# Seven block products for the gate of the last feed-forward, and the lookup masks written by ScalarE

**Profiler page.** How to read it: one execution, slowest core, us unless ns; L and a number is a source line. 1 busy time by engine, 2 the same in 40 slices (tenths; PEclk the granted TensorE clock), 3 DMA queues, 4 the chain that set the end, 5 groups by cost and what they waited for, 6 DMA issues and landing times.

```text
span 3604.5 us, 42611 instructions
## 1 busy us (share of the span) xinstructions
PE 3481.1 (97%) x15612; PEld 2248.5 (62%) x15640; DVE 2054.9 (57%) x3475; ACT 1107.6 (31%) x2019; POOL 1113.3 (31%) x1144
## 2 busy tenths in 40 slices
PE   7999999999999999989999889999999998999997
PEld 5665667666766776665666656665665664555554
DVE  6784444444444444455666778744464336888865
ACT  2443322222222222211111134434343334444420
POOL 4555443434334443421222345510011001121211
PEclk9999999999999999999999999999999999999999
DMA  5001000000000000010000000021010101111101
GB/s 186 30 1 41 1 30 1 30 1 30 1 30 30 1 30 1 12 39 12 12 24 13 30 26 13 1 50 37 18 37 21 43 1 35 36 36 47 35 18 47
DMA packets 88362, 97.86 MB, mean 27 GB/s; under 512 B 24384, under 2 KB 62656, under 8 KB 87520
## 3 DMA queue, kind: packets, MB, share of 16 engines
q1 hardware_dynamic: 88160, 95.14, 8.5%
HBM read 90.94 MB, written 4.19 MB: 26 GB/s over the span
## 4 chain that ended last, share of the span: by engine, by line
PE 90%; DVE 6%; issue 2%; ACT 1%; POOL 1%; DMA 0%; SPq 0%; DVEq 0%; POOLq 0%; another core or an unknown queue 0%; ACTq 0%
PE pp L1709 42%; PE ou L1865 11%; PE ou L1709 6%; PE sc L1709 5%; PE ou L1946 5%; PE ou L1977 5%; PE sc L1791 3%; PE tr L1809 3%; PE ou L1826 2%; PE ou L1844 2%; PE sc L1798 1%; PE sc L1780 1%; DVE small L1506 1%; PE sc L1910 1%; PE tr L1879 1%
## 5 line engine op out<-in xcount | busy, mean ns | idle before, releaser
L1709 PE MATMUL pp<-HT,W 128*128 128x512 f32 (+1 forms) x3840 | 1301.0, 491 | 22.1 <-DMA HT<-x_T 13.9
L1709 PEld LDWEIGHTS pp<-HT,W 128*128 128x128 f32 x3840 | 626.9, 192 | 567.4 <-issue 561.5
L1029 POOL TENSOR_TENSOR E<-E,small 128x512 f32<-128x512 f32 x256 | 264.3, 1053 | 1078.0 <-DVE small L1399 1078.0
L1001 POOL TENSOR_TENSOR SW<-SW,AUX 128x512 f32<-128x512 f32 x160 | 203.7, 1273 | 382.1 <-ACT SW L1139 382.0
L1138 ACT ACTIVATE SW<-pp 64x512 f32<-64x512 f32 x160 | 94.9, 593 | 657.1 <-PE pp L1709 657.0
L1709 PE MATMUL ou<-W,OT 128*128 128x512 f32 x640 | 285.4, 593 | 0.6 <-ACT OT L1290 0.6
L1144 ACT ACTIVATE E<-E 128x512 f32<-128x512 f32 x256 | 160.2, 629 | 376.8 <-DVE E L1508 375.5
L1448 DVE TENSOR_TENSOR QT<-pp,AUX 128x512 f32<-128x512 f32 x128 | 88.2, 689 | 304.7 <-ACT SW L1139 304.7
L1709 PEld LDWEIGHTS pp<-W,HT 128*128 128x128 f32 x1792 | 234.2, 191 | 16.3 <-issue 15.8
L1709 PE MATMUL pp<-W,HT 128*128 128x128 f32 (+1 forms) x1792 | 237.8, 290 | 0.0
L1506 DVE TENSOR_REDUCE small<-sc 128x8 f32<-128x512 f32 (+1 forms) x256 | 176.0, 687 | 91.7 <-PE sc L1780 45.9
(11 more groups left out here) (189 smaller groups left out, 5210.9 us busy)
## 6 DMA issues: line engine op xcount, KB each, us to landing
W<-cross_q SPq DMA_DIRECT2D x8, 1024.0 KB, 5.5
W<-cross_o SPq DMA_DIRECT2D x8, 1024.0 KB, 8.4
W<-cross_q SPq DMA_DIRECT2D x8, 768.0 KB, 4.8
W<-cross_o SPq DMA_DIRECT2D x8, 768.0 KB, 7.3
HT<-x_T SPq DMA_DIRECT2D x4, 1024.0 KB, 11.7
X<-x_tok SPq DMA_DIRECT2D x4, 1024.0 KB, 15.3
HT<-ctx_T SPq DMA_DIRECT2D x4, 1024.0 KB, 15.7
HT<-ctx_T SPq DMA_DIRECT2D x16, 256.0 KB, 4.9
```

What stands on the lines that cost most here:

```text
L1001: pool.tensor_tensor(sw3, sw3, sinv, ALU.mult).then_inc(s_swsin, 1)
L1029: pool.tensor_tensor(e3, e3, rinv[:, n % 4, 0:blocks].unsqueeze(2).to_broadcast([P, blocks, 512 // blocks]), ALU.mult).then_inc(s_prob, 1)
L1709: ins = pe.matmul(ps, lhsT, rhs, start=i == 0, stop=i == len(pairs) - 1)
```

**Old kernel.**

| What | Before |
|---|---|
| median of 3 runs (lowest to highest) | 3605.12 us (3600.23 to 3606.32) |
| profiled execution: its own time / span | 3606.36 us / 3604.5 us |
| busy: TensorE matmul | 3481.1 us (97%) |
| busy: VectorE | 2054.9 us (57%) |
| busy: ScalarE | 1107.6 us (31%) |
| busy: GpSimd | 1113.3 us (31%) |
| chain that ended last: TensorE / VectorE | 90% / 6% |
| matmuls in the program | 15612 |

**Task.**

```python
def dequant_nf4(q, absmax, shape):
    w = NF4_CODE[q.reshape(-1)]
    w = w.reshape(-1, 64) * absmax[:, None]
    return w.reshape(shape)
...
Wg = dequant_nf4(gate_q, gate_absmax, (M, HD))      # M = 1792, HD = 512
Wu = dequant_nf4(up_q, up_absmax, (M, HD))
Wd = dequant_nf4(down_q, down_absmax, (HD, M))
g = jnp.einsum('bsh,mh->bsm', x, Wg)
u = jnp.einsum('bsh,mh->bsm', x, Wu)
h = jax.nn.silu(g) * u
return jnp.einsum('bsm,hm->bsh', h, Wd)
```

**Change tried.** The gate of a task, a product of 256 x 512 by 512 x 512, is cut into quarters and computed as seven products of sums of quarters (Strassen's way, Winograd's form) in place of eight. GpSimd makes the sums of the gate weights once per set and those of the input once per group. The products use the `pp` ring one bank each; three of them accumulate on the product two places before. ScalarE copies product 0 out and applies SiLU to the first finished quarter, VectorE adds the others into SBUF in five additions, and ScalarE applies SiLU to the remaining three quarters in one instruction. The two halves of up become steps of their own, GU, after the gate. In the dequantising, the mask of a pair is now max(0, code + 1 - 2k), written by ScalarE into one of two buffers; VectorE only picks.

```diff
@@ -487,9 +487,17 @@
                 task.n = self.g1s
                 self.g1s += 1
                 task.ou_before = self.count("ou")
-                task.gate = self.use("pp", ("act",), 2)
+                task.gate = []
                 task.up = self.use("sc", ("dve",), 2)
-            self.add("G1", task=task, part=part)
+            s = self.add("G1", task=task, part=part)
+            s.gate = []
+            for k in range(2 * part, min(2 * part + 2, 7)):
+                s.gate += self.use("pp", ("act",) if k in (0, 2) else ("dve",), 1)
+            task.gate += s.gate
+
+        def up(task, c):
+
+            self.add("GU", task=task, part=c)
...
@@ -501,6 +509,8 @@
 
         for part in range(4):
             g1(tasks[0], part)
+        for c in range(2):
+            up(tasks[0], c)
         for i, task in enumerate(tasks):
             following = tasks[i + 1] if i + 1 < len(tasks) else None
             if following:
@@ -510,7 +520,11 @@
             for part in range(3):
                 if following:
                     g1(following, part + 1)
+                if following and part == 2:
+                    up(following, 0)
                 g2(task, part)
+            if following:
+                up(following, 1)
             self.finish_norm()
         g2(tasks[-1], 3)
...
+        silu_flat = PTf.rearrange("p (r n) -> p r n", r=2)
+        gate_held_first = SUMf[:, 3072:3584].rearrange("p (r n) -> p r n", r=2)
...
+        dq_masks = [VBf[:, 512:1024].bitcast(BF16), W[:, 3072:3584].bitcast(BF16)]
         dq_odd = KR[:, 1024:1536].bitcast(U16)
...
+        def dq_mask(n):
+
+            return dq_masks[n % 2 if n >= early_pairs else 0]
 
...
             return wslot(wset)[:, 2048:3072].rearrange("p (k n) -> p k n", k=4)
+
+        def gate_sums_of(sub):
+
+            buf = W[:, 8192:9216] if sub % 2 else KR[:, 0:1024]
+            return buf.rearrange("p (k c n) -> p k c n", k=4, c=2)
+
+        def block_sums(group):
+
+            area = paired[:, :, group * GB:(group + 1) * GB, 0, :].rearrange("p k (c b) s -> p k c b s", c=2)
+            return [area[:, k] for k in range(4)]
+
+        def last_blocks(group):
+
+            at = group * GB
+            return [paired[:, 2 * r:2 * r + 2, at + h:at + h + 4, 1, :] for r in range(2) for h in (0, 4)]
+
+        def by_quarter(w):
+
+            return [w[:, 2 * r:2 * r + 2, c * P:(c + 1) * P] for c in range(2) for r in range(2)]
 
         def held_of(group):
 
...
@@ -1072,6 +1117,37 @@
                     pool.tensor_tensor(t[:, 1, :], t[:, 0, :], a11, ALU.subtract).then_inc(s_hsum, 1)
                     pool.wait_ge(s_hsum, 4 * task.n + 3)
                     pool.tensor_tensor(t[:, 3, :], a12, t[:, 1, :], ALU.subtract).then_inc(s_hsum, 1)
+                if st.kind == "LNT" and st.stage == 4:
+                    b11, b12, b21, b22 = last_blocks(st.group)
+                    t = block_sums(st.group)
+                    pool.wait_ge(by_act["tr"], st.tr[-1].act)
+                    pool.tensor_tensor(t[0], b12, b11, ALU.subtract).then_inc(s_bsum, 1)
+                    pool.wait_ge(s_bsum, 4 * st.group + 1)
+                    pool.tensor_tensor(t[1], b22, t[0], ALU.subtract).then_inc(s_bsum, 1)
+                    pool.tensor_tensor(t[2], b22, b12, ALU.subtract).then_inc(s_bsum, 1)
+                    pool.wait_ge(s_bsum, 4 * st.group + 2)
+                    pool.tensor_tensor(t[3], b21, t[1], ALU.subtract).then_inc(s_bsum, 1)
+                sums_ahead = None
+                if st.kind == "D" and st.task is cross_tasks[-1] and st.tiles[0] == 0:
+                    sums_ahead = 0
+                    pool.wait_ge(full["sc"], st.sc_before)
+                if st.kind == "G1" and st.part == 0 and st.task.group == GROUPS - 1 and st.task.sub + 1 < FSETS:
+                    sums_ahead = st.task.sub + 1
+                    if sums_ahead == 1:
+                        pool.wait_ge(full["ou"], plan.set_done[n_sets - 1])
+                    else:
+                        pool.wait_ge(full["pp"], gate_tasks[GROUPS * (sums_ahead - 1) - 1].gate[-1].n + 1)
+                if sums_ahead is not None:
+                    sub = sums_ahead
+                    a11, a12, a21, a22 = by_quarter(dq[sub % 3][:, 0:1024].rearrange("p (c n) -> p c n", c=KC))
+                    t = gate_sums_of(sub)
+                    pool.wait_ge(s_dqd, 3 * sub + 1)
+                    pool.tensor_tensor(t[:, 0], a21, a22, ALU.add).then_inc(s_gwsum, 1)
+                    pool.wait_ge(s_gwsum, 4 * sub + 1)
+                    pool.tensor_tensor(t[:, 1], t[:, 0], a11, ALU.subtract).then_inc(s_gwsum, 1)
+                    pool.tensor_tensor(t[:, 2], a11, a21, ALU.subtract).then_inc(s_gwsum, 1)
+                    pool.wait_ge(s_gwsum, 4 * sub + 2)
+                    pool.tensor_tensor(t[:, 3], a12, t[:, 1], ALU.subtract).then_inc(s_gwsum, 1)
                 if st.kind == "G1" and st.part == 0 and st.task.group == 0:
                     task = st.task
...
@@ -1088,7 +1164,7 @@
                     pool.tensor_tensor(t[:, 1, :], b22, t[:, 0, :], ALU.subtract).then_inc(s_dsum, 1)
                     pool.wait_ge(s_dsum, 4 * task.sub + 3)
                     pool.tensor_tensor(t[:, 3, :], b21, t[:, 1, :], ALU.subtract).then_inc(s_dsum, 1)
-                if st.kind == "G1" and st.part == 3:
+                if st.kind == "GU" and st.part == 1:
                     task = st.task
                     h = hgate[:, task.n % 2]
                     a11, a21, a12, a22 = (h[:, c, n:n + 256] for c in range(2) for n in (0, 256))
...
-                        act.wait_ge(s_pick, n - 1)
+                        act.wait_ge(s_pick, n - 2 if n >= early_pairs + 3 else n - 1)
                     dst = dq_pair(n)
                 act.activation(dst, dq_odd, ACT.Identity, bias=even_code[:, k:k + 1],
                                scale=float(STEP[k])).then_inc(s_pair, 1)
+                if k and n >= early_pairs:
+                    if k == 1 or n == early_pairs:
+                        act.wait_ge(s_dqb, m + 1)
+                    act.wait_ge(s_pick, n - 1 if n > early_pairs else n)
+                    act.activation(dq_mask(n), dq_b, ACT.Relu, bias=below_code[:, k - 1:k]).then_inc(s_dqe, 1)
                 if k == 0:
                     if m:
                         act.wait_ge(s_pick, m * (PAIRS - 1))
                     act.wait_ge(s_dqq, 16 * (m + 1))
                     act.activation(dq_b, dq_q, ACT.Copy).then_inc(s_dqb, 1)
 
-            act.wait_ge(s_init, 3 + PAIRS)
+            act.wait_ge(s_init, 2 + 2 * PAIRS)
...
@@ -1314,16 +1395,26 @@
                         act.wait_ge(full["tr"], u.n + 1)
                         act.activation(chosenT[:, c, :], bank("tr", u)[:, 0:256].bitcast(BF16),
                                        ACT.Copy).then_inc(by_act["tr"], 1)
-                if st.kind == "G1" and st.part in (0, 2):
-                    task = st.task
-                    u = task.gate[st.part // 2]
+                if st.kind == "G1" and st.part in (0, 1):
+                    task = st.task
+                    r, u = task.n % 2, st.gate[0]
                     if task.n >= 2:
                         act.wait_ge(by_dve["sc"], gate_tasks[task.n - 2].up[1].dve)
                     elif task.n:
                         act.wait_ge(s_pick, early_pairs)
+                    elif st.part == 0:
+                        act.wait_ge(full["ou"], gate_tasks[0].ou_before)
                     act.wait_ge(full["pp"], u.n + 1)
-                    act.activation(silu[:, task.n % 2, st.part // 2, :], bank("pp", u)[:, :],
-                                   ACT.Silu).then_inc(by_act["pp"], 1)
+                    if st.part == 0:
+                        act.activation(gate_held_first[:, r, :], bank("pp", u)[:, 0:256],
+                                       ACT.Copy).then_inc(by_act["pp"], 1)
+                    else:
+                        act.activation(silu_flat[:, r, 0:256], bank("pp", u)[:, 0:256],
+                                       ACT.Silu).then_inc(by_act["pp"], 1)
+                if st.kind == "G1" and st.part == 3:
+                    rest = silu_flat[:, st.task.n % 2, 256:1024]
+                    act.wait_ge(by_dve["pp"], st.gate[0].dve)
+                    act.activation(rest, rest, ACT.Silu).then_inc(s_silu, 1)
                 if st.kind in ("D", "G2"):
                     for p in range(*st.pieces):
                         pair_values(p)
...
@@ -1374,12 +1465,13 @@
                 n = m * (PAIRS - 1) + k - 1
                 if n:
                     dve.wait_ge(s_pick, n)
-                if k == 1:
-                    dve.wait_ge(s_dqb, m + 1)
-                dve.tensor_scalar(dq_mask, dq_b, 2.0 * k, None, ALU.is_ge).then_inc(s_dqe, 1)
+                if n < early_pairs:
+                    if k == 1:
+                        dve.wait_ge(s_dqb, m + 1)
```

(75 more changed lines are left out.)

**Estimate beforehand.** The prediction took TensorE to bound the last feed-forward: 23.5 us saved, 21 us of waits and about 5 us for first task and last norms gave +2.5 us, so 3608 us, range 3590 to 3626.

**After the run.** Slower: a run takes 0.86% more time than it did.

| | Before | After |
|---|---|---|
| median (lowest to highest), us | 3605.47 (3600.23 to 3606.32) | 3635.68 (3631.09 to 3639.41) |
| ratio, 95% interval | | 1.0086 (1.0069 to 1.0104) |
| span of the profiled execution, us | 3604.5 | 3637.6 |
| first gate product to the end of the span, us | 587.2 | 615.9 |
| 4th to 23rd task, mean per task, us | 19.78 | 20.38 |

The change costs 30 us. In the kernel before, the first gate product of the last feed-forward starts at 3017.3 us, so the stage begins there and not at about 3,060 us; after, it starts at 3021.7 us. A task is measured here from one task's second product of SiLU and up on VectorE to the next task's. The seven products do save what they should: without dequantising beside it a task is 0.83 us shorter. With it, it is 0.6 us longer, and the stage's first tasks are longer still.

The account below looks back on a forecast made before the run.

Parts of the forecast that it names:

- TensorE bounds the stage: Last feed-forward: TensorE sets the time, busy 50.00 of 50 us, with VectorE at 43.65 and ScalarE at 21.01.
- seven products save 0.84 us in a task, 23.5 us in all: Gate of each task: 6.02 us as seven products against 6.86, 0.84 us less, 23.5 us for 28 tasks.
- The seventh product waits for the add of the fifth: Gate: VectorE's add stands behind two picks, 3.8 us against TensorE's 3.44 us, a wait of at least 0.4 us per task.
- 0.5, 0.5, 1.2 and 2.0 us of wait over four tasks: Tasks with picks: gate waits averaging 1.05 us, longer where a matrix ends, 21 us over some 20 tasks.
- The estimate of a mask, 1.0 us: Dequantising on ScalarE: one mask takes 1.0 us, estimated from the conversion of 1.04 us.
- First task and last norms: about 5 us: Start and end of the last feed-forward: about 5 us added in all.
- the 8 tasks without picks keep their gain: Last feed-forward after picks end at about 3480 us: 8 tasks, VectorE at 20.28 of 50 us, keep their gain.
- The way to slower: Dequantising tasks: masks take ScalarE some 15 of 19 us, picks wait, 0.9 us more lost in 20 tasks; slower 0.36.

Follow-up runs that it names:

- both edits: The changed kernel with dequantising pieces going 1, 2, 2, 1 to the down steps and the first four tasks' gate by eight products: 3606.67 us, ratio 1.0003.

**Why the prediction was wrong.**

The change made the kernel 30 us slower (3635.68 us against 3605.47), where 3608 was forecast. The main cause is waits of TensorE in the new ring of gate products, the two PSUM banks that the seven products of a task take in turn. The banks are freed by VectorE and ScalarE, which work in program order, and the adds and copies that free them stand behind layer norms and behind dequantising pieces (ScalarE makes a pair's values and, since the change, its mask; VectorE picks by the mask). With one dequantising piece moved from behind the second block of gate products to a later place, and nothing else altered, the kernel took 3604.86 us. The gate by seven products costs more than the whole change: with the masks made on VectorE as before it took 3650.28 us, 45 us more than the kernel before.

The points of the prediction, one by one:

- *TensorE bounds the stage and seven products save 0.84 us in a task, 23.5 us in all.* It held. Where no dequantising runs beside it, a task went from 19.78 to 18.95 us.
- *The seventh product waits for the add of the fifth, which stands behind two picks.* It held, and it is the main cause: 28.0 us of waits for such adds in the trace. The prediction worked out VectorE's order alone; in an ordinary task the chain that ends last runs first through ScalarE: SiLU of the third product, then value and mask for two pairs, 4.2 us, then pick and add. There the two ways differ by only 0.18 us.
- *0.5, 0.5, 1.2 and 2.0 us of wait over four tasks, a mean of 1.05, in 20 tasks.* As waits these were close: 21.2 us over the 19 tasks from the 4th to the 23rd, 1.1 in each, the longest of them 2.7 us where a matrix ends. As a loss of time they were too small: the mean task of 20.38 us is 1.43 above 18.95, over the 19 tasks 27 us in place of 20. Four consecutive tasks took 19.63, 21.90, 20.37 and 19.64 us, so above 18.95 they lost 0.7, 2.95, 1.4 and 0.7, together 5.75 us, of which 4.8 us were waits. The estimate of a mask, 1.0 us, was sound: an activation of this size takes 1.135 us on ScalarE, but in a row they follow every 1.04 us. The stage also begins at 3017.3 us in the kernel before, and not at about 3,060, so the picks run beside some 23 tasks and not 20.
- *First task and last norms: about 5 us, and the 8 tasks without picks keep their gain.* This is the step that failed. In the trace the first four tasks took 14.2 us more than before, although they should have saved 3.3; the last five took 3.0 us more and should have saved 4.2. Together some 25 us of loss in place of 5. The prediction looked at the ring in the steady tasks only; only the 25th and 26th task show the full gain. At the start, VectorE comes to the first add after picks and layer norms of the stage before (a wait of 5.6 us), two groups wait for GpSimd's sums of their input (4.1 us), and after such waits TensorE ran a while at the lower of its two clocks (1.2 in place of 2.4 GHz): the granted clock was 0.50 from 3030 to 3032 us and 0.94 from 3000 to 3050 us, where it was 1.00 before. At the end three gate products waited 4.2 us for adds behind the last layer norms, and the granted clock was 0.80 to 0.86 from 3590 to 3600 us. With the gate of the first four tasks made by eight products again, the kernel took 3619.42 us, 16 us less.
- *The way to slower: ScalarE is so full with masks that every pick waits for it, 3626 us.* It isn't ScalarE's fill. With the masks moved and the gate left at eight products the kernel took 3604.24 us, the same as before, with ScalarE busy 34 of 50 us. Beside the gate of seven products the move even helps: with the masks on VectorE that gate took 3650.28 us, 15 us more than with them on ScalarE.

The trace accounts for its own difference of 33.1 us: 4.4 before the stage began, 14.2 in the first four tasks, 11.5 in the next 19 and 3.0 in the last five. The 4.4 are not shown to be the change's doing: between traces the start of the stage moved by up to 10 us (3011.9 to 3021.7 us), and 3011.9 is that of the kernel with one piece moved, whose code before the stage is that of the changed one; 2.9 of them arose at about 2715 us, where the granted clock was 0.71 for 10 us and had been 1.00 before; why it fell there in this execution is not explained.

Avoiding the two losses one at a time doesn't add up. With both edits the kernel took 3606.67 us, not the 3593 expected, in part because the moved pieces then held up the copies of an input's transposes on ScalarE (5.6 us), and the granted clock was 0.50 from 3055 to 3060 us, after that wait; the rest is not explained. Whether some order of the same work keeps the saving of 23 us is open.

The Trainium skill advises in "ScalarE: Activation LUTs", section "Rules for kernel authors", to use VectorE and not ScalarE for a rectifier, since it is faster per element. Element for element the traces agree: 1,024 columns took ScalarE 1.135 us as a rectifier and VectorE 0.48 us as a comparison. Yet here the kernel of seven products with the masks on VectorE was the slower by 15 us: VectorE's order in front of the waiting product grew, and the waits for its adds went from 28.0 to 43.0 us.

**What to carry to other kernels.**

When a product is split into more and smaller ones that turn over two banks, ask for each bank which instruction frees it and what stands before that instruction in its engine's order, not how busy the engine is. Compare that stretch, with its waits on other engines, to the work that the matmul engine has until it needs the bank; do the same at the start of the stage, where the work of the stage before still stands in the queues. Moving one background piece by one step can be worth more than the arithmetic saved, and can open the same wait elsewhere, so the whole stage has to be read again.

**What was not expected of the hardware.**

A rectifier over 128 x 1024 elements, written in bf16, took ScalarE as long as the value of a pair, written in f32: 1.135 and 1.137 us. Half the bytes written saved nothing. The Trainium skill says so in "ScalarE: Activation LUTs", section "What ACT_TABLE_LOAD costs": one element per cycle and lane, in fp32 and bf16 alike. By its figures for an activation with a bias per partition, 280 ns and 0.833 ns for each element, the estimate is 1.13 us, and the trace agrees.

The same VectorE instruction ran longer while GpSimd was at work: taking the low bits of new codes was 0.68 us in one place and 1.20 us in another of the changed kernel, beside GpSimd's sums; in the same stage of the kernel before, all 16 took 0.67 to 0.69 us. That the sums are the reason was seen in the trace only and not tested.
